# Cross-attention taken batch by batch in four PSUM banks, with the projections in runs of twelve and the tile-level work at new places

### What does this kernel compute?

```python
x = x + xattn(layernorm(x), ctx)      # 16 heads of 16: softmax(q k^T / 4) v, then wo and bo
x = x + linear_attn(layernorm(x))     # phi = elu + 1, causal prefix sums, 16 heads of 16
x = x + moe(layernorm(x))             # 8 experts, top 2, h = u * sigmoid(u) * v, hidden 512

def xattn(x1, x2):
    q = (x1 @ wq.T).reshape(b, n, 16, 16).transpose(0, 2, 1, 3)
    k = (x2 @ wk.T).reshape(b, m, 16, 16).transpose(0, 2, 1, 3)
    v = (x2 @ wv.T).reshape(b, m, 16, 16).transpose(0, 2, 1, 3)
    attn = softmax(einsum('bhnd,bhmd->bhnm', q, k) * SCALE)
    return einsum('bhnm,bhmd->bhnd', attn, v).transpose(0, 2, 1, 3).reshape(b, n, 256) @ wo.T + bo
```

### Which lines change?

- `score_ps` has four banks, one for each score matrix of a batch. The scores of a batch are one run of 12 matmuls. The transposes of its probabilities are written into the first two of these banks, and the product with the values into the third; the banks `pt_ps` and `o_ps` are gone. So the scores of a batch wait until the transposes of the one before are copied and its product is folded. No work of a batch's attention crosses into the next.
- The projections are issued in two runs of 12 matmuls per batch, behind the scores and behind the first transposes.
- Maxima, exponentials, copies and folds go by batch; ScalarE takes its copies of the projections between single exponentials.
- `phi_heads` holds 4 heads per chunk in place of 8, made with `fold_mask_sb`. The scores of the linear attention are done in two halves of the partitions, 64 rows each, in two units. The piece of expert weights has a buffer of its own.
- The work of the older tiles stands at other units; `attend` stands at unit 15 in place of 14, `mask_scores` at 14 in place of 13.

The core of the diff:

```diff
-        prob = att("prob", [P, P_SLOTS, M])
-        prob_t = att("prob_t", [P, 2, 2, 2, P])
+        prob = att("prob", [P, G, M])
+        prob_t = att("prob_t", [P, G, 2, P])
...
-        phi_heads = att("phi_heads", [P, C, 2 * JH, P])
+        phi_heads = att("phi_heads", [P, C, JH, P])
+        piece_sb = att("piece_sb", [P, PIECE])
...
-        piece = phi_heads[:].rearrange("p c j n -> p (c j n)")[:, 0:PIECE]
+        piece = piece_sb[:]
...
-        score_ps = ps("score_ps", [P, 2, 512])
-        bank = proj_ps + [score_ps[:, 0], score_ps[:, 1]] + [ps(f"bank{k}", [P, 512]) for k in range(4, 8)]
-        pt_ps, o_ps, c_ps, f_ps = bank[4:8]
+        score_ps = ps("score_ps", [P, G, 512])
+        bank = proj_ps + [score_ps[:, g] for g in range(G)] + [ps(f"bank{k}", [P, 512]) for k in range(6, 8)]
+        o_ps, c_ps, f_ps = score_ps[:, 2], bank[6], bank[7]
...
         def split_phi(engine, c):
-            src = qk_phi[:, c].unsqueeze(1).broadcast_to([P, 2 * JH, P])
-            msk = head_mask_sb[:].unsqueeze(2).broadcast_to([P, 2 * JH, P])
+            src = qk_phi[:, c].unsqueeze(1).broadcast_to([P, JH, P])
+            msk = fold_mask_sb[:].unsqueeze(2).broadcast_to([P, JH, P])
             return engine.tensor_tensor(phi_heads[:, c], src, msk, ALU.mult)
...
-            def copy_pt(t, v):
-                n = t * PAIRS + v
-                act.wait_ge(pt_done, n + 1)
-
-                if not (isinstance(t, int) and n < 2):
-                    act.wait_ge(pv_done, n - 1)
-                nc.scalar.copy(prob_t[:, v % 2], pt_ps[:].rearrange("p (g m n) -> p g m n", g=2, m=2))\
-                    .then_inc(pt_out, 1)
+            def copy_pt(t, b, half):
+                n = t * BT + b
+                act.wait_ge(pt_done, 2 * n + half + 1)
+
+                if half == 0 and not (isinstance(t, int) and n < 1):
+                    act.wait_ge(pv_done, n)
+                nc.scalar.copy(prob_t[:, 2 * half:2 * half + 2],
+                               score_ps[:, half].rearrange("p (g m n) -> p g m n", g=2, m=2)).then_inc(pt_out, 1)
             def copy_xt(t, k, dst, src):
@@ -415,24 +413,19 @@
                 nc.scalar.copy(q_t[:], f_ps[:, 0:C * P].rearrange("p (c n) -> p c n", c=C))
                 nc.scalar.copy(q_hi[:], f_ps[:, 0:C * P].rearrange("p (c n) -> p c n", c=C)).then_inc(q_out, 1)
-            def exponentials(t, v):
-                b, c = v // C, v % C
-                n = t * PAIRS + v
-
-                act.wait_ge(max_done, n + 1)
-
-                if not (isinstance(t, int) and n < 2):
-                    act.wait_ge(pt_done, n - 1)
-                    if c == 0:
-                        act.wait_ge(last_copied, t * BT + b)
-
-                if v == 0 and not first(t):
+            def exponential(t, b, g):
+                n = t * BT + b
+
+                act.wait_ge(max_done, 2 * n + g // 2 + 1)
+
+                if g == 0 and not (isinstance(t, int) and n < 1):
+                    act.wait_ge(last_copied, n)
+
+                if b == 0 and g == 0 and not first(t):
                     act.wait_ge(sums_inverted, t)
-                for half in range(2):
-                    g = 2 * c + half
-                    nc.scalar.activation(prob[:, g], score_ps[:, half, 0:M], ACT.Exp,
-                                         bias=neg_max[:, 2 * v + half:2 * v + half + 1], scale=1.0,
-                                         accum_out=row_sum[:, g, b:b + 1]).then_inc(exp_done, 1)
+                nc.scalar.activation(prob[:, g], score_ps[:, g, 0:M], ACT.Exp,
+                                     bias=neg_max[:, b * G + g:b * G + g + 1], scale=1.0,
+                                     accum_out=row_sum[:, g, b:b + 1]).then_inc(exp_done, 1)
...
-                    if late and u == 3:
+                    if late and u == 0:
+                        act.wait_ge(av_done, i - 1)
+                        if not (isinstance(i, int) and i < 3):
+                            act.wait_ge(nt_done, i - 2)
+                        nc.scalar.copy(num_t[:], c_ps[:].rearrange("p (k n) -> p k n", k=G)).then_inc(num_out, 1)
+                    if late and u == 4:
                         act.wait_ge(mt_done, i - 1)
                         nc.scalar.copy(merged_t[:], f_ps[:, 0:C * P].rearrange("p (c n) -> p c n", c=C))\
                             .then_inc(mt_out, 1)
-                    if late and u == 6:
+                    if late and u == 8:
                         copy_xt(i - 2, 2, xn3_t, f_ps)
-                    if rest and u == 8:
+                    if rest and u == 9:
                         copy_xt(i - 1, 1, xn2_t, c_ps)
-                    if nxt and u == 11:
+                    if nxt and u == 12:
                         copy_xt(i + 1, 0, xn1_t, f_ps)
                     if nxt and u == 13:
                         copy_q(i + 1)
-                    if att and u >= 2 and u % 2 == 0:
-                        copy_pt(i, u // 2 - 1)
-                    if rest and u == 0:
-                        copy_pt(i - 1, PAIRS - 1)
-                    if att and u % 2 == 0:
-                        exponentials(i, u // 2)
-                    if late and u == 6:
+                    if rest and u == 11:
+                        act.wait_ge(qkb_out, i)
+                        nc.scalar.activation(qk_min[:], qk_min[:], ACT.Exp).then_inc(qke_out, 1)
+                    if att and g == 0:
+                        if b < 2 or nxt:
+
+                            round_ctx(i + b // 2, (b + 2) % BT)
+                        exponential(i, b, 0)
+                        if b < 3 or nxt:
+                            copy_proj(i + (b + 1) // BT, (b + 1) % BT, 0)
+                        exponential(i, b, 1)
+                    if att and g == 1:
+                        exponential(i, b, 2)
+                        if b < 3 or nxt:
+                            copy_proj(i + (b + 1) // BT, (b + 1) % BT, 1)
+                        exponential(i, b, 3)
+                    if att and g == 2:
+                        copy_pt(i, b, 0)
+                        last_column(i, b)
+                    if att and g == 3:
+                        copy_pt(i, b, 1)
+                        if b < 3 or nxt:
+                            copy_proj(i + (b + 1) // BT, (b + 1) % BT, 2)
+                    if late and u == 8:
                         nc.scalar.copy(xn3[:, 1, 0:D], xn3[:, 0, 0:D]).then_inc(twin_out, 1)
                     if att and u == 4:
                         act.wait_ge(piece_in, 16 * (i + 1))
                         nc.scalar.copy(expert_hi[:, bass.ds(i * PIECE, PIECE)], piece).then_inc(piece_hi_out, 1)
-                    if late and u == 8:
+                    if late and u == 10:
                         act.wait_ge(gap_out, i - 1)
                         apart(act)
                         nc.scalar.activation(exp_gap[:, 0:1], exp_gap[:, 0:1], ACT.Exp).then_inc(gap_exp, 1)
-                    if att and g == 3:
-                        last_column(i, b)
-                    if att and g != 2 and b < 3:
-                        copy_proj(i, b + 1, min(g, 2))
-                    elif att and g != 2 and nxt:
-                        copy_proj(i + 1, 0, min(g, 2))
-                    if att and g == 0 and (b < 2 or nxt):
-
-                        round_ctx(i + b // 2, (b + 2) % BT)
-                    if rest and u == 15:
-                        act.wait_ge(av_done, i)
-                        if not (isinstance(i, int) and i < 2):
-                            act.wait_ge(nt_done, i - 1)
-                        nc.scalar.copy(num_t[:], c_ps[:].rearrange("p (k n) -> p k n", k=G)).then_inc(num_out, 1)
-                    if rest and u == 9:
-                        act.wait_ge(qkb_out, i)
-                        nc.scalar.activation(qk_min[:], qk_min[:], ACT.Exp).then_inc(qke_out, 1)
             iterations(act, body)
...
             def negative_max(t, v):
-                dve.wait_ge(score_done, t * PAIRS + v + 1)
-                nc.vector.tensor_reduce(neg_max[:, 2 * v:2 * v + 2], score_ps[:, :, 0:M], AX, ALU.max, negate=True)\
-                    .then_inc(max_done, 1)
+                half = v % 2
+                dve.wait_ge(score_done, t * BT + v // 2 + 1)
+                nc.vector.tensor_reduce(neg_max[:, 2 * v:2 * v + 2], score_ps[:, 2 * half:2 * half + 2, 0:M], AX,
+                                        ALU.max, negate=True).then_inc(max_done, 1)
...
                         dve.wait_ge(exp_done, i * UNITS)
@@ -892,12 +891,12 @@
                         if not (isinstance(i, int) and i < 2):
                             dve.wait_ge(stats_done, i - 1)
                         nc.vector.reciprocal(inv_stat[:, :, 0], row_sum[:]).then_inc(sums_inverted, 1)
-                    if att and u >= 3 and (u - 3) % G == 3:
-                        fold_o(i, (u - 3) // G)
-                    if rest and u == 2:
-                        fold_o(i - 1, BT - 1)
-
```

(174 more changed lines are left out.)

28 lines of the change are left out of this document (13 added, 15 removed).

### What does the profiler show before the change?

The page is one execution under the profiler, slowest core; times in us unless marked ns, Lnnn a source line. Parts: engine busy times, 40 slices in busy tenths (PEclk is TensorE's granted clock), DMA queues, the critical chain, the costliest instruction groups (busy, mean ns, idle before and its releaser), DMA issues. The chain is left out here.

```text
span 1652.6 us, 48792 instructions
## 1 busy us (share of the span) xinstructions
PE 1527.4 (92%) x15450; PEld 1255.7 (76%) x15451; DVE 1068.2 (65%) x2621; ACT 862.3 (52%) x2489; POOL 872.4 (53%) x991
## 2 busy tenths in 40 slices
PE   6999999999999999999999999999973699999997
PEld 5777777777777777777777777777752588888886
DVE  2566767776777766767776776766665455555554
ACT  5666656666665666656666665666640223232322
POOL 4556655665566666655665566666642133333333
PEclk9999999999999999999999999999995899999999
DMA  4122221221221222121221211222137333333332
GB/s 140 56 69 72 60 70 60 62 78 60 69 62 60 67 72 65 60 70 60 63 77 60 70 61 60 67 73 64 58 98 244 77 56 52 57 51 57 51 56 40
DMA packets 89517, 115.89 MB, mean 70 GB/s; under 512 B 9616, under 2 KB 74640, under 8 KB 89360
## 3 DMA queue, kind: packets, MB, share of 16 engines
q1 hardware_dynamic: 70240, 84.78, 17.4%
q0 software_dynamic: 17520, 30.35, 9.0%
q10 hardware_dynamic: 1728, 0.37, 0.1%
HBM read 79.61 MB, written 35.86 MB: 70 GB/s over the span
## 5 line engine op out<-in xcount | busy, mean ns | idle before, releaser
L433 ACT ACTIVATE prob<-score_ps,neg_max 128x257 f32<-128x257 f32 x512 | 239.0, 475 | 102.3 <-DVE neg_max L726 100.5
L401 ACT COPY prob_t<-bank 128x512 f32<-128x512 f32 x256 | 150.3, 587 | 201.7 <-PE bank L1133 199.0
L588 POOL TENSOR_TENSOR ctx_lo<-ctx_sb,ctx_hi 128x516 fp32r<-128x516 f32 x128 | 167.5, 1309 | 161.6 <-ACT ctx_hi L382 161.0
L726 DVE TENSOR_REDUCE neg_max<-score_ps 128x2 f32<-128x514 f32 x256 | 176.4, 689 | 76.9 <-PE score_ps L1121 76.9
L733 DVE TENSOR_TENSOR k_lo<-bank,k_hi 128x258 fp32r<-128x258 f32 x256 | 107.7, 421 | 124.9 <-ACT k_hi L390 124.9
L1133 PE MATMUL bank<-ident_sb,prob 128*128 128x128 f32 x1024 | 168.6, 287 | 0.0
L267 POOL TENSOR_TENSOR phi_heads<-qk_phi,head_mask_sb 128x1024 f32<-128x1024 f32 x32 | 89.0, 2783 | 149.5 <-DVE qk_phi L925 149.5
L526 ACT CAST hid_hi<-score_ps 128x512 fp32r<-128x512 f32 x71 | 41.6, 586 | 206.7 <-PE score_ps L1344 206.7
L390 ACT CAST k_hi<-bank 128x258 fp32r<-128x258 f32 x256 | 98.2, 384 | 73.1 <-PE bank L1102 70.8
L1133 PEld LDWEIGHTS bank<-ident_sb,prob 128*128 128x128 f32 x1024 | 107.9, 141 | 35.3 <-issue 0.2
L1028 DVE TENSOR_TENSOR hid_lo<-score_ps,hid_hi 128x512 fp32r<-128x512 f32 x71 | 49.1, 692 | 126.4 <-ACT hid_hi L526 126.4
(11 more groups left out here) (170 smaller groups left out, 4232.5 us busy)
## 6 DMA issues: line engine op xcount, KB each, us to landing
ctx_sb<-ctx_t SPq DMA_DIRECT2D x128, 257.0 KB, 3.2
phi_heads<-w_expert SPq DMA_DIRECT2D x32, 384.0 KB, 3.3
w_rest<-phi_heads SPq DMA_DIRECT2D x32, 384.0 KB, 2.3
expert_lo<-w_rest POOLq DMA_DIRECT2D x8, 1536.0 KB, 10.9
xe<-routed SPq DMA_DIRECT2D x71, 129.0 KB
x_ln<-x SPq DMA_DIRECT2D x32, 128.0 KB, 2.5
x_res<-x SPq DMA_DIRECT2D x32, 128.0 KB, 2.8
out<-x SPq DMA_DIRECT2D x32, 128.0 KB, 1.7
```

Source lines behind the costliest of these rows:

```text
L401: nc.scalar.copy(prob_t[:, v % 2], pt_ps[:].rearrange("p (g m n) -> p g m n", g=2, m=2))\
L433: nc.scalar.activation(prob[:, g], score_ps[:, half, 0:M], ACT.Exp, bias=neg_max[:, 2 * v + half:2 * v + half + 1], scale=1.0, accum_out=r ...
L588: nc.gpsimd.tensor_tensor(ctx_lo[:, b % 2], ctx_sb[:], ctx_hi[:, b % 2].bitcast(f32), ALU.subtract).then_inc(ctx_lo_out, 1)
L726: nc.vector.tensor_reduce(neg_max[:, 2 * v:2 * v + 2], score_ps[:, :, 0:M], AX, ALU.max, negate=True)\
```

### How fast was the old version?

| | |
|---|---|
| time, median of 3 runs | 1654.79 us (1653.47 to 1655.04) |
| the profiled execution's own time | 1654.41 us |
| its span | 1652.6 us |
| busy: PE, PEld (weight load) | 1527.4 us (92%), 1255.7 us (76%) |
| busy: DVE, ACT, POOL | 1068.2 us (65%), 862.3 us (52%), 872.4 us (53%) |
| granted TensorE clock from 400 to 1150 us | 1.00 |
| copy of the transposes, `prob_t` (ACT) | 587 ns each, 256 of them |
| exponential of one score matrix (ACT) | 475 ns, with 201 ns of reading the sum |
| maximum of a pair of score matrices (DVE) | 689 ns |

### What was predicted before the run?

TensorE was taken to bound the loop: 2.4 us more idle less 1.9 saved is 0.5 us per tile, 15 us over 31 tiles, less some 3 for draining tiles, so 1667 us, range 1622 to 1712.

### What happened to the run time?

The kernel now needs 16.6% more time.

The changed kernel took 1927.43 us (median of 4 runs, 1926.01 to 1931.23), the kernel before 1654.13 us beside it. The ratio is 1.1661 (95% interval 1.1646 to 1.1675): 273 us, or 17%, slower. The profiled execution took 1926.01 us, with a span of 1923.9 us.

What follows compares the result with a forecast made beforehand.

Steps and rivals of the forecast that it cites:

- the list of waits: TensorE in the loop over tiles: waits of closed batches, mask and late folds make idle time 4.1 us per tile for 1.7.
- a clock of 1.00: TensorE in the loop over tiles: taken at full clock, as read before the change; no term for a lower clock.
- the closed batch: Attention batches in the loop: waits for copies of transposes, folding steps and first exponentials add about 2 us per tile.
- late folds: Loop over tiles: folds that come late add some 0.6 us of idle TensorE time per tile.
- the mask's wait: Tile's end: attend right behind the 2.28 us mask, only 0.8 us of value products between; adds about 1.5 us.
- the saved starts: TensorE in the loop: fewer starts of scores (0.9), projections (0.8) and value products (0.2) save 1.9 us per tile.
- The rival: Loop over tiles: tile-level work covers the waits, idle stays 2.6 us per tile, about 1620 us; chance of faster 0.40.

### Why was the prediction wrong?

The forecast was 1667 us, with 1622 to 1712 as the range and slower as the likelier side. Measured were 1927 us, 273 more than the kernel before, where 12 more were forecast. The side was right, and not through the overlooked wait alone: with that and half of the mask's work taken out the kernel is still some 110 us slower. The size was too small by a factor of twenty.

- **The main cause of the outcome.** VectorE does the ranking of the routed rows (five steps) behind the phi step and six steps for the routing weights, where it had been ahead of them. Two of the five read the bank of the rank matmuls, the second of them to update `row_next`, the next free row of each expert. TensorE must write the transpose of xn1 into that bank and waits 3.0 us per tile for this step, where it had not waited. With the five ranking steps put ahead of the phi step and the weights, and nothing else changed, the kernel took 1824.0 us, 103 less. The ranking put behind the weights in the kernel before took it from 1654.4 to 1836.7 us, so this order needs neither the four banks nor the runs of twelve to do harm. With half of the step that masks the scores of the linear attention left out as well (the linear attention of heads 8 to 15 is then not computed) the kernel took 1765.8 us, 58 less again. Some 110 us above the kernel before remain. In that kernel 5.3 of the 6.5 idle us per tile are waits of batches that are closed in their banks, so they are the main part of this rest, though one experiment alone, worth 51 us, has tested it.

- **The step that failed: the list of waits.** The prediction counted idle time only from the attention's own steps and from the mask, 4.1 us per tile, and put the rest of the moved tile-level work at nothing without a reason. The ranking's new place is plain in the diff, since ranking and weights now share unit 11 on VectorE with the weights first in the text, and the transpose of xn1 on TensorE waits for the ranking. The measured idle time was 9.5 us per tile, and 3.0 of it is this wait for `row_next`.

- **The second failed step: a clock of 1.00.** The prediction took the full clock over from the kernel before. After the change the granted clock in the loop was 0.91. It fell to 1.2 GHz at every wait of 3.0 us, for 3.4 or 6.8 us, and behind 12 of the 17 waits of 1.6 us, for 3.4 us. In one tile read from start to end (701.29 to 747.60 us) the waits sum to 9.0 us out of 46.3, and 37.3 are work; with the ranking first and half of the mask the same work takes 41.3 - 7.0 = 34.3 us in a tile at a clock of 1.00. So the low clock costs 3.0 us in that tile. That halving the mask gave 74 us, where the shorter wait alone is worth (26.9 / 17 - 9.2 / 18) x 31 = 33, fits it: the low clock behind this wait was gone with it. The Trainium skill, page "TensorE: Matmul & The Clock Gate", Part 1, tells of a gate that passes 1.2 or 2.4 GHz by how busy the engine has lately been; the windows here agree, with 0.51 to 0.56 in stretches at or behind waits and 1.00 between them. The price of a wait on TensorE is then not always its length alone.

- **A term of the right kind, but too small: the closed batch.** The forecast had some 2 us per tile for the waits for exponentials, copies and folds, which come as the transposes and value products of a batch now go into its own score banks and the next scores must wait until these are copied and folded; for late folds it had 0.6 more. With the ranking first and the mask halved these waits were 103.4 us in a window of 19.4 tiles, 5.3 per tile: 2.1 for the copies of the transposes, 1.8 for the folds, 1.4 for the exponentials. The forecast took tile-level matmuls as a cover for them that often was not there: the wait for the copy is 1.15 us at unit 11, behind 1.03 us of tile-level matmuls at unit 10, because ScalarE does an exponential of the linear attention first. Letting the first six scores of a batch start ahead of the fold took the time from 1765.8 to 1714.4 us, 51 us for one of these waits; the wait for the folds fell from 1.8 to 0.8 us per tile. The remaining 60 us above the kernel before were not taken apart.

- **Nearly right: the mask's wait.** The forecast was 1.5 us more where TensorE multiplies the masked scores of the linear attention with its values (attend); measured were 1.6 for 0.4 before, thus 1.2 more. What it missed is the clock behind it. The sum of 4.1 us also takes no idle time over from the kernel before, though it had put the 1.5 on top of what was there. That did little harm: of the three waits of before, those for folds and mask are in the new ones, and the one for xn fell from 0.5 to 0.1 us per tile.

- **Right in kind, a little small: the saved starts.** The forecast was 1.9 us per tile off TensorE; the prices it names, 0.2 us for each of four batches of scores and 0.08 for each of eight starts of projections, give only 0.8 + 0.6, and with its 0.2 for the value products 1.6. In the tile without a drop of the clock TensorE's work is 34.3 us; before, with 1.4 us of waits in a tile of 38.1, it was 36.7. That is 2.4 us, which the low clock hides in the changed kernel.

- **The rival did not come.** A time of 1620 us needed idle time of 2.6 us per tile. The waits of the closed batch alone are more than that, even when the rest is mended. Spreading the projections did not cover them either: issued one part of six per unit (with the ranking first) they shortened the waits for copies and folds by 58 us in 800, made that for the exponentials 65 us longer, and the kernel took 1864.2 us, 40 more than with the ranking first alone.

The sum for the tile read is 38.1 us before, less 2.4 for the starts, plus 7.6 of waits (9.0 for 1.4), plus 3.0 for the clock: 46.3. The 3.0 and the 2.4 rest on the same two tiles, so the sum closes by construction; the mean over the loop is 46.8 us, with 9.5 us idle.

### What carries over to other kernels?

When a change moves work on several in-order engines, follow every semaphore that crosses from a helper engine to the one that bounds the kernel, and read in the helper's program what stands ahead of the release; two blocks in the same unit are ordered by the text, and here that order alone was worth 103 us. When new waits of TensorE are forecast, give a fall of the clock a price of its own: here it was 3.0 us in a tile with 9.0 us of waits. Saving starts of matmul runs by closing a stage in its own banks pays only if the independent matmuls at hand cover the chain through the other engines (maximum, exponentials, copy, fold); here 2.4 us were saved per tile and 5.3 us waited.

### What did the runs show of the hardware?

- The drop of the granted clock can follow short waits, and not each time. It came behind 1.58 us of idle TensorE (with 0.18 us idle just before) in 12 of 17 tiles and stayed away in 5, with the same waits. With the ranking first and half of the mask, where no wait was above 1.3 us, it came in 8 or 9 of 19 tiles behind waits of 1.15 and 0.46 us (0.51 from 788.0 to 791.5 us). Behind a wait of 4.97 us the low level lasted through most of 6.6 us in which TensorE was busy throughout.
- A step of VectorE over two elements per partition can take as long as one over many. In the kernel before, the copy of `token_no` to `xn`, 128x2, took 1.60 us at 647.77, while GpSimd did its 2.91 us step of `phi_heads` from 646.44. It ended at 649.37, and the step of GpSimd at 649.35. In the changed kernel it took 0.15 us (737.42), and the steps of one and two elements behind it 0.94 and 0.66 us; they ended at 738.48 and 739.18, and two steps of GpSimd at 738.46 and 739.15. These two steps lie in the wait for `row_next`, and by the 0.15 us of their neighbours some 1.3 us of its 3.0 are theirs; this is an estimate. That the steps of GpSimd cause it was not tried.
- A run of six score matmuls that follows another at once costs little: two runs take 0.92 or 1.06 us together, and one run of twelve 0.91. So most of the 2.4 us per tile must come from the starts behind transposes and other f32 work; this is argued from the timelines, and no run isolates it.
